# Working off unit 0 by itself before unit 1, with image 0's mixer and routing at other tiles of unit 1

**Profiler page.** How to read it: one execution, slowest core, us unless ns; L and a number is a source line. 1 busy time by engine, 2 the same in 40 slices (tenths; PEclk the granted TensorE clock), 3 DMA queues, 4 the chain that set the end, 5 groups by cost and what they waited for, 6 DMA issues and landing times.

```text
span 1060.5 us, 14830 instructions
## 1 busy us (share of the span) xinstructions
PE 771.8 (73%) x4324; PEld 672.1 (63%) x4324; DVE 584.1 (55%) x1315; ACT 540.0 (51%) x1455; POOL 649.8 (61%) x600
## 2 busy tenths in 40 slices
PE   5304339998977888778785479767988887887860
PEld 4203328887877877656685467656878876766750
DVE  6997791255220087999658497999585003200005
ACT  6501406565554656544358156444495664554643
POOL 1250036777776787888743546888756677777740
PEclk9555558999998989998889789998889999998995
DMA  4000133444466684443346464444247667646646
GB/s 172 1 0 0 80 125 121 143 154 148 149 225 194 209 309 130 151 126 121 121 111 216 149 218 136 143 129 133 86 152 215 215 203 250 196 149 229 182 131 237
DMA packets 54527, 163.30 MB, mean 154 GB/s; under 512 B 13792, under 2 KB 13813, under 8 KB 53936
## 3 DMA queue, kind: packets, MB, share of 16 engines
q1 hardware_dynamic: 36016, 126.65, 35.8%
q0 software_dynamic: 18432, 35.70, 12.0%
HBM read 132.93 MB, written 31.46 MB: 155 GB/s over the span
## 4 chain that ended last, share of the span: by engine, by line
PE 37%; POOL 16%; issue 16%; DMA 14%; DVE 7%; ACT 7%; SPq 1%; POOLq 0%; DVEq 0%; ACTq 0%
PE h_ps L757 14%; PE yT_ps L770 12%; POOL xg L495 9%; DMA xg<-xn_rows,tile_rows 8%; POOL y_rows L504 7%; DMA expert<-in_experts 5%; PE turn_ps L692 3%; PE acc_ps L709 3%; PE xT_ps L746 2%; PE acc_ps L729 2%; ACT work L608 2%; ACT yT L581 1%; ACT hT L570 1%; DVE stats L945 1%; ACT yr L590 1%
## 5 line engine op out<-in xcount | busy, mean ns | idle before, releaser
L504 POOL DMA_INDIRECT y_rows<-yr,tile_rows x288 | 314.8, 1093 | 170.9 <-ACT yr L590 97.2
L495 POOL DMA_INDIRECT xg<-xn_rows,tile_rows x288 | 309.4, 1074 | 173.4 <-DVEq L1178 82.2
L757 PE MATMUL h_ps<-xT,expert 128*128 128x256 f32 (+1 forms) x1408 | 311.4, 374 | 43.1 <-DMA expert<-in_experts 31.4
L570 ACT ACTIVATE hT<-h_ps,expert 128x256 f32<-128x256 f32 (+1 forms) x704 | 254.4, 439 | 112.6 <-PE h_ps L757 112.3
L757 PEld LDWEIGHTS h_ps<-xT,expert 128*128 128x128 f32 x1408 | 247.8, 213 | 69.9 <-issue 42.1
L770 PE MATMUL yT_ps<-hT,expert 128*128 128x256 f32 (+1 forms) x1408 | 288.8, 354 | 0.5 <-ACT yT L581 0.5
L770 PEld LDWEIGHTS yT_ps<-hT,expert 128*128 128x128 f32 x1408 | 243.8, 203 | 27.0 <-ACT yT L581 0.7
L1212 DVE SCALAR_TENSOR_TENSOR tok<-work,share,tok 128x128 f32<-128x128 f32 x224 | 61.1, 345 | 287.1 <-DMA work<-y_rows 286.7
L746 PE MATMUL xT_ps<-ident,xg 128*128 128x128 f32 x288 | 62.1, 299 | 118.2 <-DMA xg<-xn_rows,tile_rows 113.3
L581 ACT ACTIVATE yT<-yT_ps,expert 128x256 f32<-128x256 f32 (+1 forms) x176 | 73.4, 437 | 133.7 <-PE yT_ps L770 133.5
L558 ACT ACTIVATE xT<-xT_ps 128x256 f32<-128x256 f32 x144 | 55.5, 386 | 149.4 <-PE xT_ps L746 149.3
(11 more groups left out here) (197 smaller groups left out, 667.0 us busy)
## 6 DMA issues: line engine op xcount, KB each, us to landing
expert<-in_experts SPq DMA_DIRECT2D x176, 514.5 KB, 3.6
work<-y_rows SPq DMA_DIRECT2D x24, 512.0 KB, 6.9
xn_rows<-work SPq DMA_DIRECT2D x16, 512.0 KB, 3.2
xg<-xn_rows,tile_rows POOLq DMA_INDIRECT x288, 3.2
y_rows<-yr,tile_rows POOLq DMA_INDIRECT x288
state<-in_x SPq DMA_DIRECT2D x4, 1024.0 KB, 8.1
work<-y_rows SPq DMA_DIRECT2D x16, 256.0 KB, 6.3
out<-tok SPq DMA_DIRECT2D x4, 512.0 KB, 6.7
```

Source lines behind the costliest of these rows:

```text
L495: pool.indirect_dma_start(xg[:, s, h, :], None, xn_rows[unit], bass.IndirectOffsetOnAxis(ap=tile_rows[unit % 2][:, at, 0, h:h + 1], axis=0)) \
L504: pool.indirect_dma_start(y_rows[unit], bass.IndirectOffsetOnAxis(ap=tile_rows[unit % 2][:, at, 1, h:h + 1], axis=0), yr[:, s, h, :], None ...
L570: ins = act.activation(hT[:, s, c, cols], h_ps[c // 2][:, c % 2, cols], func, bias=expert[:, t.load(h) % W_RING, BIAS + c:BIAS + c + 1])
L757: mm = pe.matmul(h_ps[c // 2][:, c % 2, cols], expert[:, t.load(h) % W_RING, c * P:(c + 1) * P], xT[:, t.slot(2), cols], start=True, stop= ...
```

**Old kernel.**

| | before |
|---|---|
| time, median of 3 | 1064.81 us |
| the profiled execution: time, span | 1062.19 us, 1060.5 us |
| mean granted clock of TensorE | 0.864 |
| TensorE busy (matmul) | 771.8 us, 73% |
| GpSimd busy | 649.8 us, 61% |
| VectorE busy | 584.1 us, 55% |
| ScalarE busy | 540.0 us, 51% |
| DMA, mean | 154 GB/s |

**Computes.**

```python
    x = x + _L0_conv_ref(_ln_c(x), ...)          # mixer 0: couples both images
    t = _to_tokens(x)                            # 4096 tokens of 128 for each image
    t = t + _L0_ffn_ref(_ln_t(t), ...)           # experts of layer 0, tanh gelu
    x = _from_tokens(t, x)
    x = x + _L1_conv_ref(_ln_c(x), ...)          # mixer 1: weighted max-pools of each image by itself
    t = _to_tokens(x)
    t = t + _L1_ffn_ref(_ln_t(t), ...)           # experts of layer 1, exact gelu
...
    # both ffn: h = gelu(x @ W1[e] + b1[e]); y = h @ W2[e] + b2[e]; out = sum of the two chosen y times their weights
    raw_weights = jax.nn.softmax(gate_logits, axis=-1)
    top_w, top_idx = jax.lax.top_k(raw_weights, TOP_K)
```

**Change tried.** RUNS gives unit 0 a run of its own, so the string breaks between units 0 and 1 as it did between 1 and 2. Image 0's steps stand at other tiles of unit 1: reading its outputs at 0 instead of 3, the turns into channels at 2 to 4 instead of 6 to 8, the normalised turns at 5 instead of 11, and the routing at 24.6 to 33 instead of 28.6 to 38.

```diff
-RUNS = [(0, 1), (2, 3)]
+RUNS = [(0,), (1,), (2, 3)]
...
-    mixing(0, read=3, state=(6, 7, 7.6, 8), norm=11, route=(28.6, 29.3), slots=32, rows=(31, 32.6, 33, 34),
-           invert=(35.6, 36.6, 37, 38)),
+    mixing(0, read=0, state=(2, 2.6, 3, 4), norm=5, route=(24.6, 25.3), slots=28, rows=(27, 27.6, 28.6, 29),
+           invert=(31, 32, 32.6, 33)),
     mixing(1, read=0, state=(2, 2.6, 3, 4), norm=5, route=(23.6, 24.3), slots=26.6, rows=(26, 27, 27.6, 28),
            invert=(29, 30, 30.6, 31)),
```

**Estimate beforehand.** The prediction took the borders, one unit's end and the next's start, to set the time where the change acts. Unit 2 would begin at 630.7 instead of 614.75: 1064.8 + 16 = 1081 us, given as 1080 us, range 1069 to 1089.

**After the run.** Change in run time: +2.3%.

| | before | after |
|---|---|---|
| time, median of 10 | 1067.14 us (1060.47 to 1072.26) | 1091.37 us (1087.81 to 1098.58) |
| ratio, with 95% interval | | 1.0234 [1.0197, 1.0271] |
| the profiled execution: time, span | 1062.19, 1060.5 us | 1094.84, 1093.1 us |
| mean granted clock of TensorE | 0.864 | 0.852 |
| TensorE, GpSimd, VectorE busy | 771.8, 649.8, 584.1 us | 778.5, 643.1, 585.3 us |

In a later comparison, beside the split alone, the change measured 1.0287 [1.0248, 1.0326]. The kernel is slower by 24 to 30 us. No engine has much more work: the busy times differ by less than 7 us. What grew is idle time.

A forecast was written before the change was run, and what follows sets the result against it.

The forecast's parts named there:

- the sum from unit 0's last up to unit 2's first up: Last up at 350.93, unit 1 begins at 380.0, its last up 601.6, unit 2 begins at 630.7, 16 us later.
- 221.6 us for unit 1: Unit 1 from its start to its last up: as long as unit 2 takes, against 223.9 or so now.
- the drain in each border: End of a unit, last up to the outputs' load: 18.9 - 6.8 = 12.1 us once the inverts are out of it.
- the empty border: Between units 0 and 1: splitting removes the overlap, so unit 1 begins at 380.0 instead of some 4 us after 350.93.
- The border's price: At each split border, read from units 1 to 2: a drain of 12.1 us plus a refill of 17.0 us.
- a refill of 17.0: Start of a unit, from loading the outputs to the first up, behind 4 MB of outputs on the queue: 17.0 us.
- three route_invert passes: Before the last turned rows at the old border of units 1 and 2: 2.27 us each, 6.8 us off the drain.
- the weights of unit 1 would wait behind the 4 MB of outputs on one queue: At the new border, outputs and weights together were to take 17.0 us again before unit 1's first up.
- the border's 25 us: Between units 0 and 1: 25 us lost by splitting the joined run.
- The way to the other side: Unit 1's eight two-expert tiles: routing vanishes, 15 us back plus 6.8 and some 5; about 1063 us; faster by over 1% 0.06.

**Why the prediction had the direction and not the size.**

The change made the kernel slower by 24.2 us between the medians of ten runs (1067.14 to 1091.37), ratio 1.0234, against a forecast of 1080 us, 16 us over, and a range up to 1089. The step that failed is the sum from unit 0's last up to unit 2's first up, forecast as two split borders of 29.1 us and 221.6 us for unit 1 between them: the drain in each border was missized, at 12.1 us for a measured 15.9, and unit 1 took 5.8 us more. Its reason failed too: the loss was put to the empty border, and the larger part lies in the place of the moved steps.

**The main cause.** Image 0's mixer reaches its score (L794, the product with the mean of its rows) 44 to 50 us behind the issue of the read of unit 0's outputs, in all nine profiled executions, whatever stands beside it. Most of this is VectorE's work, one piece behind the other, 36.3 us before the change and 36.8 after. Its three long pieces before (combining the outputs, statistics, normalising):

```profile
375.74 17.39 DVE L1212 SCALAR_TENSOR_TENSOR tok<-work,share,tok 128x128 f32<-128x128 f32 x64 [77.14 <-DMA work<-y_rows]
393.16 6.29 DVE L1223 BATCH_NORM_STATS2 stats<-tok 128x6 f32<-128x128 f32 x32
...
403.63 8.43 DVE L957 TENSOR_SCALAR work<-tok,mean,rstd 128x128 f32<-128x128 f32 x32
```

In the kernel before 11 tiles of unit 1 had begun by the score, after the change 5, because the new plan writes the mixer's turns ahead of tiles 2 to 5, and TensorE works in the order of its program. The score came at 416.3 us before and 417.0 us after; from there to unit 2's first up took 198.5 us before and 230.4 us after. The six tiles more are 35.1 us of that, 5.9 each, where GpSimd, with its two gathers and two scatters for a tile, sets a pace of 6.3 us; the border to unit 2 gave 3.2 back. That the place of the steps does this was tried by itself: with the units split and the weights and gathers of unit 1's first tiles carried across the border, the kernel took 1067.84 us against 1065.84 (ratio 1.0026) with the steps where they had been, and 1088.78 against 1062.31 (1.0223) with them moved.

The drained border is the other part, and by itself the smaller: with units 0 and 1 split and nothing moved the kernel took 1077.67 us against 1065.84 (ratio 1.013), with the full change on the same chip 1095.78 (1.0287). In this order the split is 12 us, and what the move adds 18. The split costs by the same chain: the read of the outputs was issued at 377.4 us instead of 370.3, and the score came 11 us later, with the same 11 tiles begun.

**The two do not add up.** With only the steps moved and the units joined the ratio was 1.0312, as large as with both; counted from there, the split adds nothing. There TensorE stood 19.4 us at the turns of tiles 2 and 3; in the full change it stands 14.5 us for gathered rows and 8.0 us for weights at the border instead, during the same stretch of the same chain. This is why the border looks like the whole loss in the traces of before and after (34.8 us against 4.1) and isn't: with the weights and gathers of unit 1 carried across, the gap was 10.8 us and the ratio still 1.0223. With the steps back at their old tiles as well it was 1.0026.

**Point by point.**

- The border's price was read from the split border before unit 2, a drain of 12.1 and a refill of 17.0 us, 29.1 in all. The kind was right; measured were 15.9 and 18.9, 34.8 us. The missized term is the drain, by 3.8 us in each border. The prediction took off three route_invert passes (TensorE's products for the routing, which stood in the old border) at 2.27 us each, 6.8 us, as if they alone stood ahead of the last scatters. Without them TensorE's last turn came 4.3 us sooner (9.3 us behind the last up, against 13.6), in part because it now waits for ScalarE between its products (0.50 and 0.86 us), and GpSimd is what ends the drain, with six row scatters one behind the other. These are GpSimd's last ones in unit 1 after the change:

```profile
621.95 0.98 POOL L504 DMA_INDIRECT y_rows<-yr,tile_rows  x1 [6.74 <-ACT yr L590]
623.24 0.98 POOL L504 DMA_INDIRECT y_rows<-yr,tile_rows  x1 [0.30 <-issue]
624.72 0.98 POOL L504 DMA_INDIRECT y_rows<-yr,tile_rows  x1 [0.50 <-issue]
626.00 0.98 POOL L504 DMA_INDIRECT y_rows<-yr,tile_rows  x1 [0.30 <-issue]
627.29 0.98 POOL L504 DMA_INDIRECT y_rows<-yr,tile_rows  x1 [0.30 <-issue]
628.57 0.98 POOL L504 DMA_INDIRECT y_rows<-yr,tile_rows  x1 [0.31 <-issue]
```

They start 1.3 to 1.5 us apart, and the outputs are issued 15.9 us after the last up instead of 18.9 with the inverts. Moving three of them out of the drain gave 3.0 us, not 6.8.

- That the weights of unit 1 would wait behind the 4 MB of outputs on one queue was right: loading them ahead of the outputs cut the gap to 25.0 us. But the kernel then took 1093.95 us against 1062.31 (1.0303), no less than with the full change. The prediction took the border as the thing that sets the time; TensorE leaves it earlier and then waits 6.1 us at tile 5 for the mixer's normalised rows.

- Unit 1 was to take unit 2's 221.6 us, and took 227.4 (224.8 in another profiled execution). Where these 3 to 6 us lie is not known. The analogy was near, since unit 2 has the same plan: its mixer steps stand at tiles 2 to 5 behind a read at the border as well. With it the forecast took over the loss of the moved steps without seeing it. It never compared how many tiles stand beside the chain in either plan, and so told of the border's 25 us and the inverts, while the larger part lay in the place of the steps.

- The missing 15 us in the profile (31.0 us more from unit 0's last up to unit 2's first up, against 16 forecast) are 5.7 at the first border, 5.8 in unit 1 and 3.6 at the second border. Between the medians only 8 us are missing, 24.2 against 16.

- The way to the other side, that the routing moved out of the eight tiles with two experts each would vanish beside GpSimd's work, did not come about. The seven intervals between the ups of those tiles went from 62.4 to 55.2 us, but the four ahead of them from 27.0 to 33.3 us. Of the 7 us won, 6 were paid in the tiles just before.

**The clock and the gathers.** The granted clock was 0.61 from unit 0's last up to unit 1's first, a mean of the two levels 1.2 and 2.4 GHz: it was 0.53 while TensorE stood almost idle (362 to 387.4 us), 0.54 during the first up behind that, and 1.00 from 391 us on. The first up took 3.59 us for 8 matmuls, and the one at 395.69 us 1.89 us. That is under 2 us here, and not the cause. The Trainium skill, "TensorE: Matmul & The Clock Gate", section "Part 1: The HAM clock gate", has TensorE at 1.2 GHz when it comes from idling; this trace agrees.

The chain that ended last runs through the gather of tile 1, which needed 7.16 us to land while the outputs were read, against 2.82 us for one in the middle of unit 1 before the change. After:

```profile
371.48 7.16 DMA xg<-xn_rows,tile_rows
```

and before:

```profile
370.78 7.13 DMA xg<-xn_rows,tile_rows
...
479.88 2.82 DMA xg<-xn_rows,tile_rows
```

The first of these two rows stood beside the outputs as well, so the kernel before paid the same, and this is no part of the loss. Nor did it end the gap: the gather had landed at 378.6 us, and the first up waited for its weights until 387.4.

The Trainium skill, "DMA: Bandwidth & Descriptors", section "Issuing engines are not separate DMA queues", says that transfers started by different engines run on the same 16 DMA engines and interleave. The rows agree with it: the gathers come from GpSimd and the outputs from SyncE.

**What stays open.** The split alone measured 1.0218 [1.0137, 1.03] in four runs and 1.013 [1.0083, 1.0176] in six. The intervals overlap, and the second is the narrower and stands beside the full change on one chip, so the shares of 12 and 18 us go by it; they may be off by some 5 us. The profiled executions side with it: from unit 0's last up to unit 2's first up the split alone took 9 and 11 us more than before, the full change 28 and 31. Also, the moved steps hold the mixer's and the routing's, and no run moved one without the other. That the routing's new place costs next to nothing is read from the intervals of ups above, and not tested; nor was the pace of 6.3 us for a tile, which is read from GpSimd's rows.

**What to carry to other kernels.**

When a side chain has a fixed length, count the tiles that the program's order lets TensorE run beside it, before and after. Here the time went by that count, and an idle border and an early wait in the same stretch of the chain were one loss and not two. Moving a step to an earlier place in an in-order program helps only if its input is there by then. Price a drain by each engine in it, as taking work from one can leave the next slowest in its place.

**What the runs showed of the hardware that was not expected.**

Row scatters issued back to back from GpSimd start 1.3 to 1.5 us apart, though each shows only 0.98 us busy: 0.30 us or more of issue lies between. So six of them, and not TensorE, ended the drain of unit 0 after the change: TensorE's last work of unit 0 was at 361.9 us, the last scatter was issued at 366.4 us, and the outputs could be read from 368.5 us.

In the middle of unit 1 before the change row gathers and scatters took 1.1 to 1.5 us each, again 0.30 us apart, and GpSimd, busy for 80% of that stretch by its profile (35.3 of 43.9 us), had no pause longer than 0.3 us in it. Read by its busy share alone it would not look like the limit of that stretch, which by its rows it is.

A gather's landing went from 2.82 us to 7.16 us (7.13 before the change) beside the 4 MB of outputs, though its bytes are few (128 rows of 512 B).
